# A vision tower with experts on eight cores: norm outputs written once, a third expert sum on GpSimd, new step lists

## The chip, the cores and the metric

One Trainium2 chip; the program runs on 8 of its cores, each on its own eighth of the images, with no exchange between them. The metric is the device time of one execution in microseconds, that of the slowest core, as the median of several runs. Engines are named as in the profile: PE is TensorE (PEld its weight loads), DVE is VectorE, ACT is ScalarE, POOL is GpSimd, SP is SyncE, which only issues transfers.

## What is computed

64 images of 3x224x224 are cut into 196 patches of 16x16 and embedded in 64 channels. Then come an attention with 8 heads and shared keys and values, a layer of 8 experts (top 2, relu), a linear attention with two softmaxes, its own MLP (gelu), and an MLP (tanh gelu) that is applied only to the 97 best of the 196 tokens of an image. Cut to what matters, the reference is

```python
h = einsum('bnk,ek->bne', patchify(x, 16), tok_W) + tok_b
h = h + attn8(layernorm(h))                     # softmax(q k / 8**0.5) v, then Wo
y = layernorm(h)                                # "m"
gate = y @ Wg.T + bg                            # top 2 of 8, softmax over the two
h = h + sum_e combine[..., e] * (relu(y @ W1[e].T + b1[e]) @ W2[e].T + b2[e])
x = layernorm(h)                                # "3"
z = layernorm(x)                                # "4", times ln1_g plus ln1_b
fx = x + linear_attention(z)                    # softmax of q over 4, softmax of k over tokens
x = fx + gelu(layernorm(fx) @ W1 + b1) @ W2     # "5"
y = layernorm(h + x)                            # "6" of h4 = h + x
out = h + x + y + scatter(top_tokens, router_weight * mlp(y))
```

## The kernel before

Each core takes 8 images as 4 pairs. A pair has 392 tokens; in the token-major form they lie as 98 partitions by 4 groups of 64 channels, in the channel-major form as 64 or 128 partitions by 392 columns. There are no loops over the pairs in the code that the engines run: each engine has one hand-written list of steps, `for step, *at in (...)`, each with its pair and part, and runs it strictly in order; every step waits on semaphores for what it reads. So a step that waits holds everything behind it in its engine's list. The order of the lists is the order of the work.

The stages of a pair, with the names that matter below:

- Embedding and first attention: `tok_part` (embedding matmuls, fed by the transfer x_px), `h0_turn`, LayerNorm "a", `setup_a`, `setup_biases` (which needs the weights pack_late), scores, exps, `weigh_v`, out_proj.
- LayerNorm "m" on GpSimd: `norm_apply` (lines 440 to 450) subtracts the mean, then multiplies by rstd twice, into two copies side by side, y_n of [98, 4, 2, 64]. `turn_norm` (line 602) turns the 128 columns with one transpose for each of four groups, so that both copies lie on partitions 0 to 63 and 64 to 127. `hi_part` (line 985, ScalarE) rounds all 128 rows into x_in; `lo_part` (line 1283, VectorE) replaces rows 64 to 127 by the remainder. High and low part then make one matmul with 128 rows.
- Experts: `ff1`, relu, `ff2`; `weigh` (line 1357, VectorE) makes the products prod (printed as prob) of a pair's four pairs of experts with the combine weights; `sum_experts` (GpSimd, line 459) adds parts 1 and 2 to part 0; `moe_out` (PE, line 786) adds what is left, two parts, and turns them by matmuls with an identity:

```python
pe.wait_ge(S["prod_sum"], 2 * j + 2)
for g in range(G):
    for ep in (0, EP - 1):
        last = mm(bank[2][0:CH, g * C:(g + 1) * C], prod[j % 2][:, ep, g_cols(g)], ident2[:, :],
                  start=(ep == 0), stop=(ep == EP - 1))
```

- Linear attention: norms "3" and "4" (`norm_apply` on VectorE, lines 1514 to 1529; "4" writes n3 in two copies, 98x512), `turn_l1`, `lo_l1`, `l1_k` (waits for the low part), up to `add_fx`.
- The two MLPs: norms "5" and "6", `ln_apply` (line 1271, four tensor_scalar steps, each 98 by 2 copies of 64), `turn_l2`, `turn_l3`, then matmuls, gelu, and the choice of tokens; on GpSimd the powers (`rstd_pow`, lines 433 and 438), the base sums (`base_mlp`, `base_ffn`, `base_attn`) and the last steps of a pair.
- Fillers: `idle_front`, `idle` and `idle_end` (lines 724 to 737) issue matmuls on data that nobody reads. The list has 43 of them before the first attention and 42 in the last part.

A VectorE or PE instruction written in a helper shows the helper's line: 519 is every matmul, 606 a turn, 1176 every tensor_tensor, 1280 the applies. Buffers named prob are reused for the experts' products, pack_experts for y_n.

## Time and profile before

| what | value |
|---|---|
| median of 3 runs | 257.61 us (255.58 to 258.65) |
| the profiled execution | 259.28 us, its span 257.5 us |
| spans of the 8 cores | 257.5, 251.2, 253.1, 250.4, 255.8, 253.3, 253.1, 253.8 us |
| mean granted clock of the cores | 0.941, 0.982, 0.961, 0.982, 0.947, 0.961, 0.961, 0.961 |
| busy on core 0 | PE 239.4 us (93%), VectorE 194.4, ScalarE 148.4, GpSimd 60.4 |

The span runs from a core's first to its last instruction; the profile shows core 0, the slowest. The granted clock is the TensorE clock that the chip allowed, 1.00 for 2.4 GHz and 0.5 for 1.2 GHz. A busy PE is not PE at its peak, since a matmul at half clock counts as busy for twice as long.

### The profile page before, as it was taken

What the parts mean: (1) busy time and instruction counts of PE and PEld (TensorE: products, weight loads), DVE (VectorE), ACT (ScalarE), POOL (GpSimd) and SP (SyncE); (2) the same over time, 40 slices, a digit from 0 to 9 for tenths busy, and PEclk for the clock granted to TensorE, in tenths of its full rate; (3) what the DMA queues carried; (4) which work ended last, traced back from release to release, by engine and by line L of the source; (5) the groups of instructions that cost most, each with busy time, mean ns of one, the idle gap of its engine ahead of it and who ended that gap; (6) DMA issues with size and microseconds to landing.
All of it is one profiled execution on the core that took longest, in us unless ns stands there. A gap on an engine that the chain in (4) does not pass through costs nothing.

```text
span 257.5 us, 5811 instructions; the slowest of 8 cores (250.4 to 257.5 us)
## 1 busy us (share of the span) xinstructions
PE 239.4 (93%) x2085; PEld 175.6 (68%) x2085; DVE 194.4 (75%) x628; ACT 148.4 (58%) x458; POOL 60.4 (23%) x93
## 2 busy tenths in 40 slices
...
PEclk9999999999999999999999999999999559658997
...
GB/s 127 289 338 253 151 18 0 108 155 73 78 95 43 151 104 50 55 34 202 84 169 20 127 1 53 77 3 125 3 0 1 3 0 0 0 3 0 1 31 35
DMA packets 12541, 19.69 MB, mean 76 GB/s; under 512 B 2456, under 2 KB 9792, under 8 KB 11872
## 3 DMA queue, kind: packets, MB, share of 16 engines
q1 hardware_dynamic: 12512, 19.31, 27.4%
...
q14 instruction: 12, 0.10, 0.1%
...
## 4 chain that ended last, share of the span: by engine, by line
PE 60%; DVE 23%; issue 5%; POOL 4%; DMA 4%; ACT 2%; POOLq 0%; SPq 0%; DVEq 0%
PE bank L519 48%; DVE pack_experts L1280 5%; PE bank L656 3%; DMA x_px<-comb_scratch 3%; PE bank L683 3%; PE bank L606 3%; POOL rstd L433 2%; PE bank L658 2%; DVE prob_t L1451 2%; DVE y_a L1280 1%; DVE nmax L1296 1%; DVE prob L1363 1%; DVE st L1256 1%; DVE x L1280 1%; DVE above L1176 1%
## 5 line engine op out<-in xcount | busy, mean ns | idle before, releaser
L1002 ACT ACTIVATE prob<-bank,nmax 98x196 f32<-98x196 f32 x128 | 52.9, 429 | 16.1 <-DVE nmax L1296 15.6
L1055 ACT ACTIVATE hid<-bank,pack_late 128x392 f32<-128x392 f32 x64 | 34.2, 583 | 19.6 <-PE bank L519 19.3
L1296 DVE TENSOR_REDUCE nmax<-bank 98x2 f32<-98x392 f32 x64 | 34.3, 555 | 3.8 <-PE bank L519 3.3
L519 PE MATMUL bank<-x_a,g_sb 64*98 64x196 f32 x256 | 28.4, 340 | 0.9 <-ACT prob L1002 0.5
L1002 ACT ACTIVATION_READ_ACCUMULATOR prob<-bank,nmax 98x1 f32 x128 | 26.8, 210 | 0.0
L519 PE MATMUL bank<-x_in,w_hi 128*128 128x392 f32 x64 | 24.7, 386 | 0.4 <-DVE ctx_sb L1176 0.4
L519 PE MATMUL bank<-prob_t,v_tok 98*64 98x392 f32 x128 | 24.4, 502 | 0.4 <-DVE prob_t L1306 0.4
L433 POOL TENSOR_TENSOR rstd<-ve,pack_attn 98x4 f32<-98x4 f32 x12 | 12.4, 1031 | 51.7 <-DVE ve L1262 51.7
L519 PE MATMUL bank<-hid,pack_experts 128*64 128x392 f32 x128 | 23.5, 501 | 0.7 <-DVE prob L1363 0.7
L519 PEld LDWEIGHTS bank<-x_a,g_sb 64*98 64x98 f32 x256 | 19.5, 162 | 6.0 <-issue 5.0
L656 PEld LDWEIGHTS bank<-pack_tok,prob 64*98 64x98 f32 x256 | 17.2, 123 | 8.2 <-ACT prob L1002 4.0
L1306 DVE COPY prob_t<-bank 98x512 f32<-98x512 f32 x32 | 21.5, 672 | 1.5 <-PE bank L656 1.5
L519 PE MATMUL bank<-x_in,w_lo 128*128 128x392 f32 x64 | 21.7, 339 | 0.0
L656 PE MATMUL bank<-pack_tok,prob 64*98 64x64 f32 x256 | 20.1, 218 | 0.5 <-ACT prob L1002 0.4
L433 POOL TENSOR_TENSOR rstd_a<-ve_a,pack_attn 98x4 f32<-98x4 f32 x4 | 4.1, 1014 | 68.6 <-DVE ve_a L1262 68.6
L658 PE MATMUL bank<-pack_tok,prob 34*98 34x34 f32 x256 | 17.9, 212 | 0.0
L1176 DVE TENSOR_TENSOR x_in<-bank,x_in 64x392 fp32r<-64x392 f32 x16 | 9.1, 570 | 9.9 <-ACT x_in L988 9.6
L433 POOL TENSOR_TENSOR rstd_m<-ve_m,pack_attn 98x4 f32<-98x4 f32 x4 | 4.1, 1013 | 52.2 <-DVE ve_m L1262 52.2
L658 PEld LDWEIGHTS bank<-pack_tok,prob 34*98 34x98 f32 x256 | 15.8, 125 | 0.0
L519 PEld LDWEIGHTS bank<-hid,pack_experts 128*64 128x64 f32 x128 | 8.4, 136 | 10.7 <-issue 8.5
L519 PEld LDWEIGHTS bank<-x_in,w_hi 128*128 128x128 f32 x64 | 12.1, 188 | 5.2 <-issue 2.8
L519 PE MATMUL bank<-pack_late,ctx_r 128*98 128x64 f32 x128 | 15.1, 282 | 0.4 <-ACT ctx_r L1097 0.2
(190 smaller groups left out, 524.7 us busy)
## 6 DMA issues: line engine op xcount, KB each, us to landing
...
pack_late<-in_late_dram SPq DMA_DIRECT2D x1, 1277.5 KB, 13.5
...
```

What stands on the lines that cost most here:

```text
L433: nc.gpsimd.tensor_tensor(rstd[n][j][:, :], ve[n][j][:, :], half[:, :], ALU.pow).then_inc(S[f"pow_{n}"], 1)
L519: return nc.tensor.matmul(o, l, r, start=start, stop=stop)
L606: last = nc.tensor.transpose(o[:, g_cols(g)], y[:, g, 0:2 * C], ident[0:CH, 0:CH])
L656: upper = nc.tensor.transpose(bank[1][0:CH, k * UP:(k + 1) * UP], p[0:UP, 4 * hh + q, cols], ident[0:UP, 0:UP])
L658: lower = nc.tensor.transpose(bank[6][0:CH, k * DOWN:(k + 1) * DOWN], p[UP:CH, 4 * hh + q, cols], ident[UP:CH, UP:CH])
L683: last = nc.tensor.transpose(bank[7][0:CH, q * 128:(q + 1) * 128], ctx_t[:, q * CH:(q + 1) * CH], ident[:, :])
L1002: last = nc.scalar.activation(prob[c][0:CH, n * TOK:(n + 1) * TOK], bank[b][0:CH, i * TOK:(i + 1) * TOK], ACT.Exp, bias=nmax[c][:, n:n + 1 ...
L1055: nc.scalar.activation(hid[:, ep % 2, q % 4, :], ff1_bank(j, q)[:, 0:PAIR], ACT.Relu, bias=b1_c[:, q:q + 1]).then_inc(S["relu_done"], 1)
L1176: return V.tensor_tensor(o, x, y, op)
L1280: last = V.tensor_scalar(o, x, mv[n][j][:, g, 0:1], rstd[n][j][:, g:g + 1], ALU.subtract, ALU.mult)
L1296: V.tensor_reduce(nmax[c][:, n:n + 3:2], bank[slot_banks("q", j, s // 2)[k % 2]][0:CH, 0:PAIR].rearrange("p (n t) -> p n t", n=2), AX_X, A ...
L1306: V.tensor_copy(turned(u % 2, hh)[:, :, :, 0:UP], fresh(bank[1], UP)).then_inc(S["pt_dve"], 1)
```

## The change

Five outputs of norms are written once: "m", "5" and "6" into a y_n of [98, 4, 64], "4" into 64 columns and one of ones. A turn takes 64 columns to 64 partitions ("a" keeps its 128), ScalarE rounds 64 rows, and VectorE reads rows 0 to 63 and writes rows 64 to 127. Pairs 0 to 2 do three sums on GpSimd, and their `moe_out` takes one part; pair 3 stays as it was. All five lists are in a new order, with 23 fillers for 43 in the front and 33 for 42 in the last part. The changed code apart from the lists:

```diff
-LN = {"a": 1, "m": 2, "3": 1, "4": 1, "5": 1, "6": 1}
+LN = {"a": 1, "m": 1, "3": 1, "4": 1, "5": 1, "6": 1}
+SUMS = EP - 1
-        y_n = [w1_done[0:CH, 2 * G * C * j:2 * G * C * (j + 1)].rearrange("p (g d c) -> p g d c", g=G, d=2) for j in range(NP)]
+        y_n = [w1_done[0:CH, G * C * j:G * C * (j + 1)].rearrange("p (g c) -> p g c", g=G) for j in range(NP)]
-        n3 = per_pair("n3", [CH, G, 2 * C + 1])
+        n3 = per_pair("n3", [CH, G, C + 1])
@@ norm_apply on GpSimd @@
-                for k in range(2):
-                    tt(y_n[j][:, :, k, :], centred[:, :, :], scale, ALU.mult).then_inc(S["ln_m"], 1)
+                tt(y_n[j][:, :, :], centred[:, :, :], scale, ALU.mult).then_inc(S["ln_m"], 1)
@@ sum_experts @@
-                    pool.wait_ge(S["prod_sum"], 2 * j + ep - 1)
+                    pool.wait_ge(S["prod_sum"], SUMS * j + ep - 1)
...
-            def turn_norm(y, o, ln, j, ready):
+            def turn_norm(y, o, ln, j, ready, wide=C):
-                    last = nc.tensor.transpose(o[:, g_cols(g)], y[:, g, 0:2 * C], ident[0:CH, 0:CH])
+                    last = nc.tensor.transpose(o[0:wide, g_cols(g)], y[:, g, 0:wide], ident[0:CH, 0:CH])
@@ moe_out @@
-                pe.wait_ge(S["prod_sum"], 2 * j + 2)
+                parts = (0, EP - 1) if j == NP - 1 else (0,)
+                pe.wait_ge(S["prod_sum"], SUMS * j + (2 if j == NP - 1 else SUMS))
-                    for ep in (0, EP - 1):
+                    for ep in parts:
@@ hi_part, lo_part @@
-                nc.scalar.activation(x_in[j][:, :], src[:, 0:PAIR], ACT.Copy).then_inc(S[hi], 1)
+                nc.scalar.activation(x_in[j][0:C, :], src[0:C, 0:PAIR], ACT.Copy).then_inc(S[hi], 1)
-                tt(x_in[j][C:128, :], src[C:128, 0:PAIR], x_in[j][C:128, :].bitcast(F32),
+                tt(x_in[j][C:128, :], src[0:C, 0:PAIR], x_in[j][0:C, :].bitcast(F32),
@@ norm_apply on VectorE: "4", then "5" ("6" alike) @@
-                    tt(n3[j][:, :, 0:2 * C].rearrange("p g (k c) -> p g k c", k=2),
-                       x3[j][:, :, :].unsqueeze(2).to_broadcast([CH, G, 2, C]),
-                       rstd["4"][j][:, :].unsqueeze(2).unsqueeze(3).to_broadcast([CH, G, 2, C]),
+                    tt(n3[j][:, :, 0:C], x3[j][:, :, :], rstd["4"][j][:, :].unsqueeze(2).to_broadcast([CH, G, C]),
-                    ln_apply(n, j, lambda g: fx[j][:, g, :], lambda g: y_n[j][:, g, :, :], "l2_xt", j)
+                    ln_apply(n, j, lambda g: fx[j][:, g, :], lambda g: y_n[j][:, g, :], "l2_xt", j)
@@ the list of TensorE, its first line @@
-                    (idle_front, 6), (idle_front, 6), (idle_front, 5), (tok_part, 0, 0, 2), (tok_part, 0, 2, 4),
...
```

VectorE in the transition from the experts to the last part, before. The prob rows are products of pair 3 (from bank 3, bank 2, bank 3: parts 1, 2 and 3), pack_experts<-fx1 is the apply "5" of pair 1, x_in2 the low part of pair 2, ctx_sb0 the sum h4 of pair 0, and pack_experts<-ctx_sb0 the apply "6" of pair 0.

```order
L1363 SCALAR_TENSOR_TENSOR prob0<-bank3,pack_late,g_sb1 128x392
L1280 TENSOR_SCALAR pack_experts<-fx1,mv_51,rstd_51 98x128 x4
L1176 TENSOR_TENSOR x_in2<-bank0,x_in2 64x392
L1176 TENSOR_TENSOR ctx_sb0<-bank5,base0 98x256
L1256 BN_STATS st_60<-ctx_sb0 98x6 x4
L1259 BN_AGGR mv_60<-st_60 98x2 x4
L1262 TENSOR_SCALAR ve_60<-mv_60 98x4
L1405 TENSOR_REDUCE kmax2<-prob_t0 32x2
L1363 SCALAR_TENSOR_TENSOR prob0<-bank2,pack_late,g_sb1 128x392
L1280 TENSOR_SCALAR pack_experts<-ctx_sb0,mv_60,rstd_60 98x128 x4
L1363 SCALAR_TENSOR_TENSOR prob0<-bank3,pack_late,g_sb1 128x392
```

The same place after; the lines of the code have moved up by four.

```order
L1359 SCALAR_TENSOR_TENSOR prob0<-bank3,pack_late,g_sb1 128x392
L1172 TENSOR_TENSOR x_in2<-bank0,x_in2 64x392
L1172 TENSOR_TENSOR ctx_sb0<-bank5,base0 98x256
L1252 BN_STATS st_60<-ctx_sb0 98x6 x4
L1255 BN_AGGR mv_60<-st_60 98x2 x4
L1258 TENSOR_SCALAR ve_60<-mv_60 98x4
L1276 TENSOR_SCALAR pack_experts<-fx1,mv_51,rstd_51 98x64 x4
L1401 TENSOR_REDUCE kmax2<-prob_t0 32x2
L1276 TENSOR_SCALAR pack_experts<-ctx_sb0,mv_60,rstd_60 98x64 x4
L1359 SCALAR_TENSOR_TENSOR prob0<-bank2,pack_late,g_sb1 128x392
L1359 SCALAR_TENSOR_TENSOR prob0<-bank3,pack_late,g_sb1 128x392
```

The low part of pair 2 and the sum of pair 0 moved ahead of the apply "5" of pair 1, and the product of part 2 moved behind the apply "6" of pair 0.

GpSimd from the sums of pair 2 (prob1) to the first sum of pair 3 (prob0), before. rstd_50 is the power for norm "5" of pair 0, rstd_32 and rstd_42 those of norms "3" and "4" of pair 2, base the base sum of a pair's MLP (two rows each), x3b1 that of the linear attention of pair 1.

```order
L463 TENSOR_TENSOR prob1<-prob1 128x392 x2
L433 TENSOR_TENSOR rstd_50<-ve_50,pack_attn 98x4
L433 TENSOR_TENSOR rstd_32<-ve_32,pack_attn 98x4
L469 TENSOR_TENSOR base0<-h,fx0 98x256
L471 TENSOR_TENSOR base0<-base0,pack_late 98x256
L438 TENSOR_TENSOR rstd_42<-ve_42,pack_attn 98x4
L483 TENSOR_TENSOR x3b1<-x31,pack_late 98x256
L433 TENSOR_TENSOR rstd_51<-ve_51,pack_attn 98x4
L463 TENSOR_TENSOR prob0<-prob0 128x392
L469 TENSOR_TENSOR base1<-h,fx1 98x256
L471 TENSOR_TENSOR base1<-base1,pack_late 98x256
```

The same place after.

```order
L463 TENSOR_TENSOR prob1<-prob1 128x392 x2
L434 TENSOR_TENSOR rstd_50<-ve_50,pack_attn 98x4
L463 TENSOR_TENSOR prob1<-prob1 128x392
L469 TENSOR_TENSOR base0<-h,fx0 98x256
L471 TENSOR_TENSOR base0<-base0,pack_late 98x256
L434 TENSOR_TENSOR rstd_32<-ve_32,pack_attn 98x4
L439 TENSOR_TENSOR rstd_42<-ve_42,pack_attn 98x4
L483 TENSOR_TENSOR x3b1<-x31,pack_late 98x256
L469 TENSOR_TENSOR base1<-h,fx1 98x256
L471 TENSOR_TENSOR base1<-base1,pack_late 98x256
L434 TENSOR_TENSOR rstd_51<-ve_51,pack_attn 98x4
L463 TENSOR_TENSOR prob0<-prob0 128x392
```

The third sum of pair 2 has come in behind the power rstd_50, and the base sums of pairs 0 and 1 now stand ahead of the powers rstd_32 and rstd_51.

TensorE from its start, before: x_in3 into bank2 are the fillers of the front, x_px0 the embedding of pair 0, h_t0 its turn, pack_attn the first of the weights' set-up.

```order
L519 MATMUL bank2<-hid 128x392 x4
L519 MATMUL bank2<-x_in3 128x392 x17
L519 MATMUL bank0<-x_px0,pack_tok 64x196 x8
L519 MATMUL bank2<-x_in3 128x392 x6
L519 MATMUL bank0<-x_px0,pack_tok 64x196 x4
L519 MATMUL bank2<-x_in3 128x392 x6
L598 MATMUL bank0<-pack_tok,h_t0 98x128 x2
L519 MATMUL bank2<-x_in3 128x392 x3
L519 MATMUL bank1<-pack_attn 128x64
```

The same place after.

```order
L519 MATMUL bank2<-hid 128x392 x4
L519 MATMUL bank2<-x_in3 128x392 x9
L519 MATMUL bank0<-x_px0,pack_tok 64x196 x12
L519 MATMUL bank2<-x_in3 128x392 x2
L594 MATMUL bank0<-pack_tok,h_t0 98x128 x2
L519 MATMUL bank2<-x_in3 128x392 x4
L519 MATMUL bank1<-pack_attn 128x64
```

Of the 32 fillers shown before, 15 are left; the embedding's twelve matmuls stand in one piece.

## Rows read from the trace of the kernel before

**Rows 1.** The span in 40 slices: granted clock of TensorE in tenths.

```profile
PEclk9999999999999999999999999999999559658997
```

**Rows 2.** Span and mean granted clock of cores 0, 3 and 5.

```profile
core 0: 257.5 us, clock 0.941
...
core 3: 250.4 us, clock 0.982
...
core 5: 253.3 us, clock 0.961
```

**Rows 3.** Windows, core 0: us, busy PE, PEld, DVE, ACT, POOL; granted clock; DMA.

```profile
24.00:118.00 94.00, 91.09 (x1103) 60.04 (x1100) 85.02 (x211) 72.50 (x307) 5.84 (x7) 1.00 0.30 85
118.00:187.00 69.00, 66.89 (x478) 48.14 (x477) 49.53 (x192) 41.55 (x92) 24.82 (x29) 1.00 0.33 74
187.00:200.00 13.00, 9.57 (x66) 5.79 (x65) 12.00 (x37) 7.19 (x15) 6.83 (x8) 1.00 0.00 1
200.00:257.50 57.50, 49.23 (x302) 45.01 (x302) 39.70 (x168) 23.31 (x38) 18.19 (x24) 0.74 0.03 8
```

**Rows 4.** Windows of the spells at half clock: two of core 0, then one of core 3.

```profile
199.50:213.50 14.00, 13.58 (x69) 12.84 (x70) 9.75 (x45) 4.26 (x7) 2.51 (x3) 0.51 0.01 1
220.00:234.00 14.00, 13.63 (x64) 13.06 (x65) 8.55 (x43) 6.20 (x10) 0.30 (x1) 0.51 0.00 1
...
193.50:197.00 3.50, 3.47 (x10) 1.49 (x12) 2.12 (x11) 2.40 (x5) 1.71 (x2) 0.51 0.01 2
```

**Rows 5.** Timeline, core 0, transition: start, us, engine, line, work, [idle before <- releaser].

```profile
187.66 0.41 DVE L1176 TENSOR_TENSOR fx<-bank,x3b 98x256 f32<-98x256 f32 x1
...
190.41 1.02 POOL L463 TENSOR_TENSOR prob<-prob 128x392 f32<-128x392 f32 x1
190.47 2.81 DVE L1280 TENSOR_SCALAR pack_experts<-fx,mv,rstd 98x128 f32<-98x128 f32 x4 [0.61 <-POOL rstd L433]
...
193.93 0.44 PE L519 MATMUL bank<-x_in,wqk_hi 128*128 128x392 f32 x1 [1.72 <-DVE x_in L1176]
...
196.73 2.48 DVE L1280 TENSOR_SCALAR pack_experts<-ctx_sb,mv,rstd 98x128 f32<-98x128 f32 x4
...
199.89 2.90 PE L519 MATMUL bank<-pack_late,prob 128*98 128x64 f32 x16 [1.71 <-DVE prob L1363]
```

**Rows 6.** Timeline, core 0: one moe_out and its successor; two undisturbed applies.

```profile
143.15 1.52 PE L519 MATMUL bank<-pack_late,prob 128*98 128x64 f32 x16
144.48 0.43 PE L519 MATMUL bank<-x_in,w_hi 128*128 128x392 f32 x1
...
165.79 0.98 DVE L1280 TENSOR_SCALAR x<-h,mv,rstd 98x64 f32<-98x64 f32 x4
...
177.95 1.11 DVE L1280 TENSOR_SCALAR pack_experts<-fx,mv,rstd 98x128 f32<-98x128 f32 x4
```

**Rows 7.** Groups by line and shape: count | busy us, mean ns | idle before, releaser.

```profile
L463 POOL TENSOR_TENSOR prob<-prob 128x392 f32<-128x392 f32 x8 | 8.2, 1025 | 12.4 <-DVE prob L1363 12.4
...
L450 POOL TENSOR_TENSOR pack_experts<-centred,rstd_m 98x256 f32<-98x256 f32 x8 | 4.9, 629 | 0.3
...
L1176 DVE TENSOR_TENSOR n<-x,rstd 98x512 f32<-98x512 f32 x4 | 2.8, 693 | 0.3
...
L606 PEld LDWEIGHTS bank<-pack_tok,pack_experts 98*128 98x128 f32 x48 | 5.3, 155 | 5.0 <-DVE pack_experts L1280 3.9 <-issue 0.6 <-ACT comb_t L1062 0.2
...
L656 PEld LDWEIGHTS bank<-pack_tok,prob 64*98 64x98 f32 x256 | 17.2, 123 | 8.2 <-ACT prob L1002 4.0
...
L1097 ACT ACT_TABLE_LOAD x6 | 7.7, 1283 | 0.1
```

**Rows 8.** Front, core 0: timeline of PE and SP; then transfers, median us to landing.

```profile
3.24 0.76 SPq L339 DMA_DIRECT2D pack_late<-in_late_dram  x1
...
15.75 1.51 PE L519 MATMUL bank<-x_in 128*128 128x392 f32 x7
...
pack_late<-in_late_dram SPq DMA_DIRECT2D x1, 1277.5 KB, 13.5
```

More of the change, by code:

```diff
@@ L425, in _ @@
             for j in range(NP):
[L426 removed]
+                for t, v in ((m_bd[j][:], 0.0), (q_t[j][:], 0.0), (m_wide[j][:], 0.0), (ql_wide[j][:], 0.0), (n3[j][:, :, C:C + 1], 1.0)):
                     nc.gpsimd.memset(t, v).then_inc(S["zeroed"], 1)
@@ L477, in base_ffn @@
                 pool.wait_ge(S["ln_6"], LN["6"] * (j + 1))
-                nc.gpsimd.tensor_tensor(base[j][:, :, :], y_n[j][:, :, 0, :], h4[j][:, :, :], ALU.add).then_inc(S["l3_base"], 1)
+                nc.gpsimd.tensor_tensor(base[j][:, :, :], y_n[j][:, :, :], h4[j][:, :, :], ALU.add).then_inc(S["l3_base"], 1)
             def base_attn(j):
@@ L815, in l1_g @@
                     for c in range(2):
-                        last = mm(chain[j][0:C + 1, 256 + m * 32:256 + (m + 1) * 32], n3[j][:, 2 * c + m, C:2 * C + 1],
+                        last = mm(chain[j][0:C + 1, 256 + m * 32:256 + (m + 1) * 32], n3[j][:, 2 * c + m, :],
                                   k_t[j][:, 2 * c + m, :], start=(c == 0), stop=(c == 1))
@@ L898, in turn_l2 @@
             def turn_l2(j):
-                turn_norm(flat(y_n[j]), chain[j], "ln_5", j, "l2_xt")
+                turn_norm(y_n[j], chain[j], "ln_5", j, "l2_xt")
             def turn_l3(j):
-                turn_norm(flat(y_n[j]), chain[j], "ln_6", j, "l3_xt")
+                turn_norm(y_n[j], chain[j], "ln_6", j, "l3_xt")
             def l1_qm(j):
@@ L961, in _ @@
-                    (turn_xm, 2), (ff1, 1, 1), (moe_out, 0), (ff1, 1, 2), (ff1, 1, 3), (ff2, 1, 0), (ff2, 1, 1),
-                    (ff1, 1, 4), (turn_l1, 0), (ff1, 1, 5), (gate_mm, 2), (ff1, 1, 6), (ff2, 1, 2), (ff1, 1, 7),
-                    (turn_gate, 2), (ff1, 2, 0), (l1_k, 0), (turn_xm, 3), (ff1, 2, 1), (ff2, 1, 3), (ff1, 2, 2),
-                    (gate_mm, 3), (moe_out, 1), (ff1, 2, 3), (l1_kt, 0), (ff2, 2, 0), (ff2, 2, 1), (ff1, 2, 4),
-                    (l1_g, 0), (turn_l1, 1), (ff1, 2, 5), (l1_qm, 0), (ff1, 2, 6), (turn_gate, 3), (l1_k, 1),
@@ L966, in _ @@
-                    (l1_mt, 0), (ff1, 2, 7), (l1_attn, 0), (ff1, 3, 0), (ff2, 2, 2), (ff2, 2, 3), (l1_kt, 1),
-                    (ff1, 3, 1), (moe_out, 2), (ff1, 3, 2), (l1_g, 1), (turn_l2, 0), (ff1, 3, 3), (l1_qm, 1),
-                    (ff1, 3, 4), (l2_in, 0, 0), (l1_mt, 1), (ff2, 3, 0), (l2_in, 0, 1), (l1_attn, 1), (ff1, 3, 5),
-                    (ff2, 3, 1), (turn_l1, 2), (ff1, 3, 6), (l2_out, 0), (ff1, 3, 7), (l1_k, 2), (ff2, 3, 2),
-                    (ff2, 3, 3), (turn_l2, 1), (l1_kt, 2), (moe_out, 3), (l1_g, 2), (l2_in, 1, 0), (l1_qm, 2),
@@ new lines, in _ @@
+                    (ff1, 0, 1), (turn_gate, 0), (ff1, 0, 2), (turn_xm, 1), (ff2, 0, 0), (ff1, 0, 3), (gate_mm, 1),
+                    (ff1, 0, 4), (ff2, 0, 1), (out_proj, 3, 0), (out_proj, 3, 1), (out_proj, 3, 2), (out_proj, 3, 3),
+                    (ff1, 0, 5), (h1_turn, 3), (ff1, 0, 6), (turn_gate, 1), (ff1, 0, 7), (ff2, 0, 2), (ff1, 1, 0),
+                    (ff2, 0, 3), (ff1, 1, 1), (turn_xm, 2), (ff1, 1, 2), (moe_out, 0), (ff1, 1, 3), (gate_mm, 2),
+                    (ff1, 1, 4), (ff2, 1, 0), (ff2, 1, 1), (ff1, 1, 5), (turn_gate, 2), (ff1, 1, 6), (ff2, 1, 2),
@@ new lines, in _ @@
+                    (ff1, 1, 7), (ff1, 2, 0), (turn_l1, 0), (turn_xm, 3), (ff2, 1, 3), (ff1, 2, 1), (l1_k, 0),
+                    (ff1, 2, 2), (gate_mm, 3), (ff1, 2, 3), (moe_out, 1), (ff1, 2, 4), (l1_kt, 0), (ff2, 2, 0),
+                    (ff2, 2, 1), (ff1, 2, 5), (l1_g, 0), (turn_l1, 1), (l1_qm, 0), (ff1, 2, 6), (turn_gate, 3),
+                    (ff1, 2, 7), (l1_mt, 0), (l1_k, 1), (ff2, 2, 2), (l1_attn, 0), (ff1, 3, 0), (l1_kt, 1),
+                    (ff2, 2, 3), (ff1, 3, 1), (l1_g, 1), (ff1, 3, 2), (turn_l2, 0), (ff1, 3, 3), (moe_out, 2),
@@ new lines, in _ @@
+                    (l2_in, 0, 0), (l1_qm, 1), (ff2, 3, 0), (l1_mt, 1), (l2_in, 0, 1), (ff1, 3, 4), (l1_attn, 1),
+                    (ff1, 3, 5), (ff2, 3, 1), (turn_l1, 2), (l2_out, 0), (ff1, 3, 6), (l1_k, 2), (ff1, 3, 7),
+                    (ff2, 3, 2), (ff2, 3, 3), (turn_l3, 0), (turn_l2, 1), (l1_kt, 2), (moe_out, 3), (l2_in, 1, 0),
+                    (l1_g, 2), (idle, 2, 7), (l2_in, 1, 1), (l1_qm, 2), (l2_out, 1), (idle, 1, 7), (l1_mt, 2),
+                    (l3_w, 0), (turn_l1, 3), (l1_attn, 2), (idle, 4, 7), (idle, 1, 7), (l1_k, 3), (idle, 4, 7),
```

327 lines of the change are left out of this document (159 added, 168 removed).

## The prediction

> **What bounds the kernel now.** I read the slices of the span first: the granted clock is full for two thirds of the run and drops to half in a few slices near the end [rows 1]. Then the cores: their spans differ by 7.1 us, and the longer ones have the lower mean clock [rows 2]. Then TensorE's busy time by stage on the slowest core [rows 3]. From 24 to 118 us (embedding and first attention) PE is busy 91.1 of 94.0 us and VectorE 85.0; from 118 to 187 (experts) PE is busy 66.9 of 69.0 and no other engine comes near. So up to 187 us the time is PE's, and there is little idle time to win: an edit pays only if it takes instructions off PE. From 187 to 200 this turns round: PE is busy 9.6 of 13.0, VectorE 12.0. After 200 PE looks busy again, but at a mean clock of 0.74.
>
> The spells at half clock are what separates the cores [rows 4]. Core 0 has two long ones of about 13.7 us (the windows are rounded outwards to half microseconds), at 199.5 and 220 us; core 3 has two short ones, 6.8 us together, the first of them shown. Against cold time (time at half clock) the spans go from 250.4 us at 6.8 to 257.5 at 27.4: 0.345 us of span for each cold microsecond. Core 5, with one long and one short spell (17.1 cold), lies at 253.3, where this line gives 253.9; it is one of four such cores. Part of a spell costs nothing, because PE would otherwise run fillers or wait there.
>
> What precedes the spells is in the timeline of the transition [rows 5]. VectorE's apply of the norm "5" of pair 1 took 2.81 us at 190.47, beside a GpSimd sum that started at 190.41. Behind it stood the low part x_in of pair 2, and PE waited 1.72 us for that at 193.93. Then the apply "6" of pair 0 took 2.48 us, behind it stood the last expert product, and PE waited 1.71 us at 199.89. The long spell starts there.
>
> **The change part by part.** The sum is made against the profiled execution: span 257.5 us, time 259.28, so 1.78 lie outside the span. That execution lies 1.67 above the median of the runs, 257.61.
>
> *Sums on GpSimd.* Three of the four moe_out steps lose 8 of their 16 matmuls. The step took 1.33 us from its start to the next operation's (143.15 to 144.48) [rows 6], so half is 0.66, and three of them 2.0 us off a PE that is the bound: −2.0. GpSimd pays three more sums of 1.025 us [rows 7] and saves four multiplies of 0.629 by writing the norm "m" once: +0.6 net on an engine that is busy 24.8 of 69 us [rows 3]. The new price is a wait: moe_out now needs the third sum, which can start only after the last product. Bounds: nothing, if PE has queued work to that point (the new list puts expert matmuls ahead of moe_out), and three whole sums, 3.1. I take 0.6, near the lower end, because GpSimd's sums wait for VectorE's products already (12.4 us over eight) and not the reverse.
>
> *Written and turned once.* The turns of m, 5, 6 and 4 load 64 columns in place of 128 as weights. A load of 98x128 takes 155 ns, one of 98 rows by 64 takes 123 [rows 7]; 64 loads make 2.0 us at most, but loads lie beside matmuls, and I take 0.4 on the path. The high and low parts handle the same 392 columns a row and stay at their durations. On VectorE an apply of four 98x128 took 1.11 us undisturbed (177.95) and one of four 98x64 took 0.98 (165.79) [rows 6]: halving the width gives 0.13, and for eight applies 1.0. That is small, since the instruction count stays. Halving the multiply n gives at most half of its 693 ns [rows 7], four times, while PE is the bound. Up to moe_out of pair 2: −2.0 − 0.4 + 0.6 = −1.8.
>
> *New order, transition.* VectorE now does the low part x_in2 ahead of apply "5" of pair 1; PE's wait of 1.72 hangs on that and should go. GpSimd does both base steps of pair 1 ahead of the power that apply "5" needs, so the apply comes later, when fewer 98x256 steps stand beside it. If apply "6" falls from 2.48 to about 1.4 (what a narrower one, half beside a GpSimd step, could take: an estimate between 0.98 and 2.48), that gives 1.1. Against it, the product of the third part now also stands behind apply "6", one operation of some 0.6 us (an estimate: half of the sum's 1.025, between the 0.41 of a 256-wide add and the 0.69 of n). What is late next is the same wait as now, for the last product: 1.72 + 1.1 − 0.6 = 2.2. The bounds are 0 (the waits only move) and 3.4 (both waits go, 1.72 + 1.71). I take −1.5, since what PE did not wait for before was done partly inside that idle time.
>
> *Front.* 20 of 43 fillers go; seven took 1.51 us [rows 8], so some 4.3 us of PE's work falls away. But the front ends when the weights of pack_late land: issued at 3.24, 13.5 us later, 16.75. What needs them starts behind the last fillers, at 15.75 + 1.51 = 17.26, less the overlap of the last matmul, about 17.2. Gain at most 0.4; I take −0.4. The cost is cover: PE idles some 4 us before 17 us where it was kept busy (rival 4).
>
> *Order elsewhere.* In the stretches up to 187 PE has 2.9 + 2.1 us of idle time in all [rows 3]; moves there can hide no more than that, and I take nothing, between −2.5 and +2.5. SP's late reads and writes keep their distance from the steps that need them. ScalarE gains one load of a gelu table (1.283 us [rows 7]); it is busy 23.3 of the last 57.5 us [rows 3], and that idle time hides it; at worst it costs its 1.3 us.
>
> *Tail.* Applies "5" and "6" of pairs 1 to 3 stand on the chain in the tail; halved widths give 0.13 each undisturbed, more beside GpSimd. I take −0.6, between 0 and −1.8 (one apply stretched as at 190.47 less, 2.81 − 0.98).
>
> *Sum.* −1.8 − 1.5 − 0.4 − 0.6 = −4.3 at equal clock. For the clock: of the two PE waits before the spells the first should go and the second stay in part. So I expect the slowest core to have about what cores 2, 5, 6 and 7 have now, 17.1 cold microseconds in place of 27.4: −10.3 × 0.345 = −3.6. 257.5 − 4.3 − 3.6 = 249.6 in the span, 251.4 with 1.8 around it. I add 0.6, one VectorE operation, for a wait that a wholly new order can bring: **252.0 us**, 2.8% below the profiled execution and 2.2% below the median.
>
> **Rivals.** *1. The long spells stay.* The clock fell after waits on several cores at once, and the tail has fewer fillers (33 for 42). Then only the work counts: 257.5 − 4.3 + 1.8 = 255.0, and 256.5 if the transition gives nothing. For it: one wait for the last product remains. Against: the first wait's cause is moved.
>
> *2. The spells go.* If no core has more than core 3's 6.8 us, its 250.4 is the base: 250.4 − 4.3 + 1.8 = 247.9. For it: two cores were there already; against: that needs all eight.
>
> *3. The third sums hold up PE.* GpSimd runs the sums in the stretch in which VectorE makes the products, and VectorE is stretched while GpSimd runs: 2.81 and 2.48 us [rows 5] where 1.11 is undisturbed [rows 6]. With the whole price of three sums, 3.1 more than in the forecast: 255.1. For it: the dependency is new in all three pairs. Against: GpSimd's idle time there. The Trainium skill ("SBUF — State Buffer", "Who interferes with whom") says that VectorE and GpSimd share one port pair, and that whoever issues first holds it for the whole instruction while the other blocks fully. By that rule each added sum can cost VectorE up to its own length, the same 3.1; the two stretched applies, 1.7 and 1.4 us over, agree.
>
> *4. The front turns cold: slower.* The clock falls here after PE stood idle [rows 4, 5]. The front loses 4.3 us of fillers, and the attention that follows is PE's own stretch (91.1 of 94.0), where half clock costs in full: a cold microsecond does half a microsecond's work, 0.5 us lost. A spell as long as the long ones, 13.7 us, costs 6.9: 252.0 + 6.9 = 258.9; with rival 1 as well, 255.0 + 6.9 = 261.9. The change is slower than 257.6 from (257.6 − 252.0) / 0.5 = 11.2 cold us on. For it: no other part of the run has lost as much cover. Against: PE has no waiting to do once the weights are there, and the lists put the new embedding matmuls together.
>
> That the narrow writes do not do what they say is left as a small case: VectorE's gain of 0.13 an apply could vanish, and nothing above changes by more than a microsecond.
>
> **How the numbers follow.** Forecast 0.40, rival 1 0.22, rival 2 0.15, rival 3 0.11, rival 4 0.12. The range, 247.0 to 257.5, holds rival 2 with 0.9 to spare, rivals 1 and 3 with the bounds of the transition and of the order, and leaves rival 4 out above. One per cent of the median, 2.6 us, is about what a measurement tells from no change: faster is below 255.0, slower above 260.2. The forecast (0.37 of its 0.40), rival 2 (0.15), half of rivals 1 and 3 less a little (0.14) make 0.66 faster. The other halves, a part of rival 4 near 258.9 and the forecast's rest make 0.24 the same; the colder part of rival 4 and mishaps of the order 0.10 slower.
>
> **What would show it.** Right: moe_out of pairs 0 to 2 at about 0.7 us from start to next; no PE wait over 0.5 us ahead of the first; l1_k of pair 2 with no wait on x_in; moe_out of pair 3 some 10.3 us after the add fx of pair 1 ends (188.07 to 199.89, 11.8, before [rows 5]), and 3.7 us earlier in the span, near 196.2; at most one long spell at half clock on the slowest core; a front at full clock. Wrong: a cold spell before 40 us (rival 4), two long spells behind 190 us (rival 1), or moe_out of pairs 0 to 2 waiting for GpSimd by a microsecond each (rival 3).

## The result, and the profile after

The changed kernel takes 245.57 us (median) beside 257.41 for the kernel before; the ratio is 0.956, with a 95% interval of 0.947 to 0.965. It is faster, as forecast, but by 12 us where 5.6 were forecast, and 1.4 us below the range. Now and then an execution of any of these kernels falls into a slower state (269.2 us here, once): ratios and intervals leave such executions out, medians do not. In the profiled execution the span of the slowest core is 243.7 us (core 7) for 257.5 (core 0).

The granted clock in the 40 slices of core 7 (compare [rows 1]): the loss now lies in the front, and the last third is at full clock up to the last slice.

```profile
PEclk9995799999999999999999999999999999999996
```

The cores (compare [rows 2]): they still differ by 6.0 us, now because of the front.

```profile
core 4: 237.7 us, clock 0.991
...
core 7: 243.7 us, clock 0.970
```

Four marks on TensorE, read as starts in the timelines, and the end of its last matmul divide the span. The last row is what stands behind that end.

| us | before, core 0 | after, core 7 | after, core 4 |
|---|---|---|---|
| start to first scores | 24.43 | 28.17 | 22.71 |
| scores to moe_out of pair 2 | 153.17 | 152.91 | 152.47 |
| moe_out of pair 2 to that of pair 3 | 22.29 | 16.06 | 16.03 |
| moe_out of pair 3 to the end of the last matmul | 52.75 | 41.60 | 41.64 |
| to the end | 4.86 | 4.96 | 4.85 |

So the gain lies behind 177 us, 17.4 us on the slowest cores, and 3.7 of it are given back in the front. The second and third rows are to be read together: the new list puts two ff1, l1_g and turn_l2 ahead of moe_out of pair 2, which before took 2.34 us behind it (178.92 to 181.26). At equal work the stretch from the scores to moe_out of pair 2 gained 2.6 us on core 7, the transition (from moe_out of pair 2 to that of pair 3) 3.9. Core 0 was the longest of the eight before in the first of these (152.4 to 153.2 us); between the medians of the cores it gained 2.3.

Windows over the transition, before and then after on core 0 (columns as in [rows 3]): PE's idle time there fell by 2.9 us (22.29 − 18.78 = 3.51 before, 0.59 now), its busy time by 3.3, of which the 2.34 moved out of the window, and VectorE has 5.9 us less work, some of it moved out too.

```profile
177.60:199.89 22.29, 18.78 (x134) 13.16 (x133) 20.27 (x70) 13.88 (x27) 11.19 (x14) 1.00 0.04 11
```

```profile
177.81:193.87 16.06, 15.47 (x111) 10.76 (x110) 14.38 (x60) 11.67 (x23) 9.74 (x12) 1.00 0.01 2
```

The timeline after, core 0, where [rows 5] stand for before: l1_k of pair 2 has no wait, the two applies take 0.98 and 0.96 us for 2.81 and 2.48, and moe_out of pair 3 has no wait over 0.5 us in front of it.

```profile
188.64 0.34 PE L519 MATMUL bank<-x_in,wqk_hi 128*128 128x392 f32 x1
...
189.85 0.98 DVE L1276 TENSOR_SCALAR pack_experts<-fx,mv,rstd 98x64 f32<-98x64 f32 x4
190.02 1.03 POOL L434 TENSOR_TENSOR rstd<-ve,pack_attn 98x4 f32<-98x4 f32 x1 [1.28 <-DVE ve L1258]
191.22 0.96 DVE L1276 TENSOR_SCALAR pack_experts<-ctx_sb,mv,rstd 98x64 f32<-98x64 f32 x4
...
193.87 0.56 PE L519 MATMUL bank<-pack_late,prob 128*98 128x64 f32 x4
```

A half moe_out takes 0.72 us from its start to the next operation's (1.33 in [rows 6]): 0.61 less, where 0.66 was worked out.

```profile
143.58 0.91 PE L519 MATMUL bank<-pack_late,prob 128*98 128x64 f32 x8
144.30 0.42 PE L519 MATMUL bank<-x_in,w_hi 128*128 128x392 f32 x1
```

Windows of core 7 and then core 4 after: in both PE is busy for 0.98 of the 2.0 us from 14 to 16, and then core 7 runs at half clock and core 4 does not. Behind 197 us core 7 has no long spell.

```profile
14.00:16.00 2.00, 0.98 (x6) 0.65 (x4) 1.81 (x6) 0.00 (x0) 0.86 (x1) 1.00 0.94 304
17.00:28.00 11.00, 11.00 (x54) 7.06 (x54) 1.62 (x9) 2.27 (x5) 0.00 (x0) 0.53 0.75 224
...
197.14:243.70 46.56, 35.98 (x289) 30.81 (x289) 37.59 (x169) 23.97 (x39) 19.69 (x25) 0.95 0.03 10
```

```profile
14.00:16.00 2.00, 0.98 (x9) 0.90 (x8) 1.46 (x5) 0.00 (x0) 0.00 (x0) 1.00 1.01 301
17.00:28.00 11.00, 10.58 (x109) 7.26 (x108) 5.32 (x25) 5.95 (x22) 0.00 (x0) 1.00 0.78 280
```

The hole is the wait for pack_late, 1.02 us on core 4 and 1.24 on core 7; before, fillers stood there and PE did not wait.

```profile
15.10 1.05 PE L519 MATMUL bank<-pack_late 64*128 64x1 f32 x8 [1.02 <-DMA pack_late<-in_late_dram]
```

```profile
16.22 0.94 PE L519 MATMUL bank<-pack_late 64*128 64x1 f32 x7 [1.24 <-DMA pack_late<-in_late_dram]
```

### The profile page after: what moved, and what is told of

It is laid out like the page before. It is cut to its first block, busy times and chain, and to the rows that moved or that the text cites. A ratio compares the mean times of both kernels' runs of the same rounds, so it can differ in the third digit from the quotient of the medians.

```text
span 243.7 us, 5708 instructions; the slowest of 8 cores (237.7 to 243.7 us)
## 1 busy us (share of the span) xinstructions
PE 226.1 (93%) x2032; PEld 158.8 (65%) x2032; DVE 184.3 (76%) x628; ACT 149.1 (61%) x459; POOL 61.9 (25%) x92
## 4 chain that ended last, share of the span: by engine, by line
PE 64%; DVE 21%; DMA 5%; issue 3%; POOL 2%; ACT 2%; SPq 1%; POOLq 0%; DVEq 0%; ACTq 0%
PE bank L519 50%; DMA pack_late<-in_late_dram 5%; PE bank L652 4%; PE bank L679 3%; DVE prob_t L1447 3%; PE bank L602 3%; DVE pack_experts L1276 2%; DVE x_in L1172 2%; PE bank L654 2%; DVE nmax L1292 2%; DVE st L1252 1%; POOL rstd L434 1%; DVE mv L1255 1%; DVE ql L1172 1%; DVE ctx_sb L1172 1%
## 5 line engine op out<-in xcount | busy, mean ns | idle before, releaser
L519 PE MATMUL bank<-prob_t,v_tok 98*64 98x392 f32 x128 | 24.5, 504 | 0.5 <-issue 0.5
L1302 DVE COPY prob_t<-bank 98x512 f32<-98x512 f32 x32 | 21.7, 679 | 2.2 <-PE bank L652 2.0
L463 POOL TENSOR_TENSOR prob<-prob 128x392 f32<-128x392 f32 x11 | 11.3, 1027 | 19.2 <-DVE prob L1359 19.0
L1008 ACT ACTIVATE prob_t<-bank 98x272 f32<-98x272 f32 x32 | 12.9, 404 | 4.1 <-PE bank L654 3.8
L519 PEld LDWEIGHTS bank<-prob_t,v_tok 98*64 98x64 f32 x128 | 8.0, 136 | 10.0 <-issue 9.3
```

The source lines that it names most:

```text
L463: nc.gpsimd.tensor_tensor(prod[j % 2][:, 0, :], prod[j % 2][:, 0, :], prod[j % 2][:, ep, :], ALU.add).then_inc(S["prod_sum"], 1)
L519: return nc.tensor.matmul(o, l, r, start=start, stop=stop)
L1008: nc.scalar.activation(turned(u % 2, hh)[:, :, :, UP:CH], fresh(bank[6], DOWN), ACT.Copy).then_inc(S["pt_act"], 1)
L1302: V.tensor_copy(turned(u % 2, hh)[:, :, :, 0:UP], fresh(bank[1], UP)).then_inc(S["pt_dve"], 1)
```

## The experiments

**Code or order.** Theory 1: the order of the lists made the gain. Theory 2: the narrow writes and the third sums made it. The first kernel is the changed one with the lists of before, the second the one before with the changed lists.

```diff
 # e1: lists of before, GpSimd's with the third sums, for pairs 1 and 2 likewise
+(sum_experts, 0, 2), (sum_experts, 0, 3),
 # e2: changed lists, GpSimd's without them, for pairs 1 and 2 likewise
-(sum_experts, 0, 3),
```

> The code of the change (norms written once, third sum on GpSimd for pairs 0 to 2, one-part moe_out) under the step lists of before; each third sum stands right behind the second one. Theory 1 (the new order made the gain, by taking away both waits of PE in the transition): only the work of the code counts, some 2 to 3 us, so a median of 254 to 256, the waits of PE ahead of l1_k of pair 2 and moe_out of pair 3 stay above 1 us each, and long spells at half clock stay behind 195 us. Theory 2 (the code made it, because narrow applies are not stretched by GpSimd): the two waits fall below 0.5 us, the time from moe_out of pair 2 to that of pair 3 falls from 22.3 to some 18, and the median is 250 or less.

> The new step lists with the code of before (norms written twice, two sums on GpSimd, two-part moe_out), without the third sums in the GpSimd list. Theory 1 (order): 247 to 249, that is the changed kernel plus the 2 to 3 us of work, with PE waits under 0.5 us ahead of l1_k of pair 2, and no long spell at half clock. Theory 2 (code): 252 or more, the applies of norms 5 and 6 in the transition stretched to 2 us and more, PE waiting over 1 us, long spells at half clock back.

Measured: 256.75 us for the code alone (258.05 before on the same chip; ratio 0.998, interval 0.994 to 1.002), just above the 254 to 256 expected, and 253.7 for the order alone: one execution at 249.5, three at 253.5 to 254.2, and no ratio. That median lies in theory 2's range, but the signs that theory 2 asked for in the transition are not in the trace (applies of 1.1 us, PE idle for 0.5 us in all); the front explains it at least in part, as its eight cores had between 3.4 and 17.1 us at half clock ahead of 45 us in the profiled execution. PE's waits ahead of l1_k of pair 2 and moe_out of pair 3 stayed with the code alone (1.21 and 1.60 us on core 0). Long spells behind 195 us stayed with it too (10.2 to 13.7 us on seven cores) and went with the order alone (3.4 at most), as theory 1 had it. Stretch by stretch, as medians of the cores without cold time in the stretch, with the lowest and highest; in the last row no core before and none of the code alone is free of it, so there the cores with at most 3.4 us stand:

| us | before | code alone | order alone | both |
|---|---|---|---|---|
| scores to moe_out of pair 3 | 174.7 (174.7 to 175.5) | 174.6 (173.8 to 175.3) | 172.2 (171.7 to 173.4) | 168.7 (168.4 to 169.0) |
| of that, the transition | 22.3 | 22.1 | 16.8 | 16.0 |
| moe_out of pair 3 to the end of the last matmul | 45.1 | 43.3 | 42.6 | 41.6 |

(Last row: before cores 1 and 3, and code alone core 3, each with 3.4 us at half clock; order alone core 6, both cores 3, 4 and 7, with none.) In the first row the code is worth nothing that stands out of the spread of the cores under the old lists, and 3.5 us under the new ones. One thing that ate it up under the old lists: moe_out of pairs 1 and 2 waited 0.30 and 0.55 us for the new third sum there, and at most 0.1 us in the changed kernel. Code alone, core 0:

```profile
176.34 0.91 PE L519 MATMUL bank<-pack_late,prob 128*98 128x64 f32 x8 [0.55 <-POOL prob L463]
```

What the order changed shows best in the groups of the applies "5" and "6", sixteen tensor_scalar each; before, code alone, order alone, after:

```profile
L1280 DVE TENSOR_SCALAR pack_experts<-fx,mv,rstd 98x128 f32<-98x128 f32 x16 | 7.5, 528 | 0.7 <-POOL rstd L433 0.6
L1280 DVE TENSOR_SCALAR pack_experts<-ctx_sb,mv,rstd 98x128 f32<-98x128 f32 x16 | 7.0, 494 | 0.9 <-POOL rstd L433 0.8
```

```profile
L1277 DVE TENSOR_SCALAR pack_experts<-fx,mv,rstd 98x64 f32<-98x64 f32 x16 | 6.9, 494 | 1.4 <-POOL rstd L434 1.4
...
L1277 DVE TENSOR_SCALAR pack_experts<-ctx_sb,mv,rstd 98x64 f32<-98x64 f32 x16 | 6.5, 468 | 0.9 <-POOL rstd L434 0.8
```

```profile
L1279 DVE TENSOR_SCALAR pack_experts<-fx,mv,rstd 98x128 f32<-98x128 f32 x16 | 5.5, 401 | 0.4 <-POOL rstd L433 0.4
...
L1279 DVE TENSOR_SCALAR pack_experts<-ctx_sb,mv,rstd 98x128 f32<-98x128 f32 x16 | 4.4, 335 | 1.2 <-POOL rstd L433 1.2
```

```profile
L1276 DVE TENSOR_SCALAR pack_experts<-fx,mv,rstd 98x64 f32<-98x64 f32 x16 | 4.0, 309 | 0.4 <-POOL rstd L434 0.4
...
L1276 DVE TENSOR_SCALAR pack_experts<-ctx_sb,mv,rstd 98x64 f32<-98x64 f32 x16 | 3.9, 305 | 1.2 <-POOL rstd L434 1.2
```

Eight applies fell from 14.5 to 7.9 us. Half the width under the old lists gives 1.1 of that; the order without it gives 4.6. Theory 1 holds for the larger part, and the two together give 0.9 more than the sum of each alone.

**The step that held PE.** The changed kernel with the old place of one VectorE step, and the kernel before with its new place.

```diff
 # e4, changed kernel
-(lo_l1, 2),
+(norm_apply, 1, "5"), (lo_l1, 2),
 # e7, kernel before
-(norm_apply, 1, "5"), (lo_l1, 2),
+(lo_l1, 2), (norm_apply, 1, "5"),
```

> The changed kernel with one step moved back: VectorE does the apply of norm 5 of pair 1 ahead of the low part of pair 2, as before. Theory 1 (this order is what held PE): the apply runs beside GpSimd's sum from 187.7 us and takes 1.4 to 2.8 us, PE waits 1.0 to 2.4 us ahead of l1_k of pair 2, moe_out of pair 3 comes 1 to 2 us later, and some cores fall to half clock there: 247 to 250. Rival (the place of the low part does not matter any more once the apply is narrow): PE waits under 0.7 us, 245 to 246.

> The kernel before with one step moved: VectorE does the low part of pair 2 ahead of the apply of norm 5 of pair 1. Theory (VectorE's chain with the two applies stretched beside GpSimd is the bound of the transition, and the wait of PE only stands in for it): the wait ahead of l1_k goes, the wait ahead of moe_out of pair 3 grows to some 2.9 us, moe_out of pair 2 to that of pair 3 is 0.6 us shorter, 21.7, and the applies stay at 2.4 to 2.9 us; a median within 1.5 of before. Rival (the prediction's step, that the first wait is worth its 1.72): 20.5 to 20.8 between the two moe_out, 255 or less.

In the changed kernel the step back costs 1.7 us: 17.75 between the two moe_out for 16.06, with PE waiting 1.29 us. The median, 250.61, is just above the expected range; in the profiled execution a core spent 20.5 us at half clock between 16 and 48 us, so it is no measure of this step. No long spell followed that wait on any core.

```profile
185.45 1.75 DVE L1276 TENSOR_SCALAR pack_experts<-fx,mv,rstd 98x64 f32<-98x64 f32 x4
...
187.84 0.45 PE L519 MATMUL bank<-x_in,wqk_hi 128*128 128x392 f32 x1 [1.29 <-DVE x_in L1172]
```

In the kernel before, the same move gives only 0.6 us: 21.7 between the two moe_out for 22.3, on all cores, and a median of 257.73 for 258.13 (ratio 0.996, interval 0.991 to 1.001). The wait ahead of l1_k is gone and that ahead of moe_out of pair 3 has grown from 1.71 to 2.33 us (2.9 was expected; another 0.67 came ahead of l1_kt). The applies stay long.

```profile
190.40 2.74 DVE L1280 TENSOR_SCALAR pack_experts<-fx,mv,rstd 98x128 f32<-98x128 f32 x4
...
195.99 2.48 DVE L1280 TENSOR_SCALAR pack_experts<-ctx_sb,mv,rstd 98x128 f32<-98x128 f32 x4
...
199.15 1.06 PE L519 MATMUL bank<-pack_late,prob 128*98 128x64 f32 x5 [2.33 <-DVE prob L1363]
```

So the transition of before is bound by VectorE's chain, and a wait of PE that is taken away without shortening that chain comes back in good part at the next meeting. All eight cores still fell to half clock there, for 10.2 to 13.7 us from 198 to 202 us on.

**GpSimd beside the apply.** The kernel before, with two of GpSimd's steps moved behind a power; VectorE's and PE's lists are as before.

```diff
-(rstd_pow, 1, "5"), (sum_experts, 3, 1), (base_mlp, 1), (rstd_pow, 0, "6"), (base_attn, 2), (sum_experts, 3, 2),
+(rstd_pow, 1, "5"), (rstd_pow, 0, "6"), (sum_experts, 3, 1), (sum_experts, 3, 2), (base_attn, 2), (base_mlp, 1),
```

> The kernel before with GpSimd's list changed in one place: the first sum of pair 3 and the base steps of pair 1 come behind the power of norm 6 of pair 0, so that nothing of 98x256 or 128x392 runs on GpSimd beside the apply of norm 5 of pair 1. VectorE's and PE's lists stay. Theory (an apply is stretched only by the wide GpSimd steps that run beside it): that apply takes 1.1 to 1.3 us in place of 2.81, the apply of norm 6 of pair 0, which now has the sums beside it, 2.3 to 2.9; moe_out of pair 2 to that of pair 3 20.4 to 20.9 in place of 22.3. The median falls by less than 2 us, since the long spells may stay. Rival (the apply is long for another reason, its order or its 128 columns): 2.4 us and more, 22 us or more between the two.

The apply "5" of pair 1 takes 1.12 us for 2.81, on 128 columns and at its old place. The apply "6", which now has both sums and the base sum x3b beside it, 2.9 us of wide steps, takes 2.93 (2.48 before). The time between the two moe_out is 21.05, 1.2 less, just above the 20.4 to 20.9 expected; PE's wait ahead of l1_k is gone, and that ahead of moe_out of pair 3 is 2.14 us. The median is 257.6 for 258.22, with spells of 10.2 us behind that wait on six cores. The theory holds, the rival falls.

```profile
190.15 1.12 DVE L1280 TENSOR_SCALAR pack_experts<-fx,mv,rstd 98x128 f32<-98x128 f32 x4 [0.61 <-POOL rstd L433]
...
194.64 2.23 POOL L463 TENSOR_TENSOR prob<-prob 128x392 f32<-128x392 f32 x2
194.70 2.93 DVE L1280 TENSOR_SCALAR pack_experts<-ctx_sb,mv,rstd 98x128 f32<-98x128 f32 x4
...
196.83 0.73 POOL L483 TENSOR_TENSOR x3b<-x,pack_late 98x256 f32<-98x256 f32 x1
```

**The third sums.** The changed kernel with two sums and a two-part moe_out for all pairs.

```diff
-SUMS = EP - 1
+SUMS = 2
-                parts = (0, EP - 1) if j == NP - 1 else (0,)
+                parts = (0, EP - 1)
 # and GpSimd's list without the third sums
```

> The changed kernel without the third sums on GpSimd: two sums and a moe_out of two parts for all pairs, norms written once, lists as changed. Theory (the sums are worth their half moe_out, 0.66 us three times, less the waits for the third sum): scores to moe_out of pair 3 some 1.5 to 2.0 us longer than in the changed kernel, 170.2 to 170.7, a median of 247 to 248. Rival (GpSimd's third sums cost PE or VectorE as much as they save): 168.7 and 245 to 246.

From scores to moe_out of pair 3: 169.96 us on core 4 (no cold time in the stretch), 1.46 more than core 4 of the changed kernel (168.50); the forecast had 1.4 (2.0 less 0.6 of waits). That is a little short of the 170.2 expected; between the medians of the cores without cold time it is 1.7 (170.4 for 168.7). Nearly all of it lies ahead of moe_out of pair 2: the transition takes 16.25 us with the full moe_out of that pair and 16.04 with the half one, because PE waits 0.53 us for a low part behind the half one and not behind the full one. The median of 251.35 is 3 us above what was expected; in the profiled execution two cores spent 13.7 and 17.1 us at half clock in the front, which is the likely reason; that cost is not shown to come from the sums.

**The waits and the clock.** The kernel before with fillers in PE's two waits of the transition, which are added work and move nothing.

```diff
+            def cover(n):
+                pe.wait_ge(S["l1_fx"], 2)
+                idle(n, CHAIN[1])
-(l1_k, 2),
+(cover, 10), (l1_k, 2),
-(moe_out, 3),
+(idle, 10, 7), (moe_out, 3),
```

> The kernel before with 20 more fillers, 10 ahead of l1_k of pair 2 and 10 ahead of moe_out of pair 3, in the two waits of PE of 1.7 us each; nothing else is moved. Theory (PE's idle time in these waits is what lets the clock fall at 199.5): no long spell from 195 to 214 on any core, moe_out of pair 2 to that of pair 3 unchanged at 22.1 to 22.6, later spells may stay, a median of 251 to 254. Rival (the clock falls for something else, or the spell costs little because VectorE sets the pace there): 256 to 259.

The long spell at 199.5, which five cores had before, is gone on every core; two cores have 6.8 us at half clock from 204 and 205 on. The two moe_out are 22.40 apart, 0.1 more than before. But the median is 256.65 for 258.13 (ratio 0.997, interval 0.992 to 1.002), in the rival's range: a spell at 217, behind later waits, now has 10 to 14 us on four cores (on two before), and the slowest core is one of them. Cores with one short spell of 3.4 us end at 248.9 to 250.3. The first spell goes as the theory has it, the gain does not come. Core 0:

```profile
195.00:203.50 8.50, 8.16 (x68) 6.07 (x64) 8.16 (x29) 5.13 (x10) 3.44 (x4) 1.00 0.01 3
203.50:211.00 7.50, 7.48 (x39) 6.83 (x39) 5.78 (x29) 2.05 (x4) 2.00 (x2) 0.54 0.00 0
217.50:231.50 14.00, 13.71 (x64) 13.14 (x65) 8.55 (x42) 6.27 (x10) 0.39 (x1) 0.51 0.01 1
```

**The front.** Three ways to fill the holes of the changed kernel, and a control, the changed kernel again, on the same chip as e10 and e12.

```diff
 # e3
-(idle_front, 4), (setup_biases,)
+(idle_front, 10), (setup_biases,)
 # e5: the 43 front fillers of before, in their places
 # e10: e12's last two lines, and 14 fillers ahead of the embedding, 8 ahead of setup_biases
 # e11: the changed kernel, unaltered
 # e12: e5, and
-(l2_out, 1), (idle, 1, 7), (l1_mt, 2),
+(l2_out, 1), (idle, 6, 7), (l1_mt, 2),
-(l3_w, 0), (turn_l1, 3),
+(l3_w, 0), (idle, 3, 7), (turn_l1, 3),
```

> The changed kernel with 10 fillers in place of 4 ahead of setup_biases, six more, some 1.3 us, in the place where PE waits 1.0 to 1.2 us for pack_late. Theory (this idle time is what lets the clock fall at 17 us on seven of eight cores): no spell at half clock before 40 us, the slowest core at 239 to 240 in place of 243.7, a median of 241 to 242.5. Rival (the clock falls for want of work over a longer stretch, or the spell costs nothing because the front waits for transfers anyway): spells at 17 to 28 us stay, or go without gain, 244 to 247.

> The changed kernel with the 43 front fillers of before in the places of before, all else as changed. Theory (holes in PE's work at 8 to 11 and 14 to 16 us let the clock fall, at 17 or at 33 us): PE busy without a hole from 4 to 24 us, no spell at half clock before 45 us on any core, scores starting at 24.5 to 25.5 on all cores, spans of 238.5 to 241, a median of 241 to 243. Rival (the fillers cost as much as they save, and spells come at 33 us all the same): 244 to 247.

> The changed kernel with fillers added only where PE waits: 14 for 9 ahead of the embedding, 8 for 4 ahead of setup_biases, 6 for 1 ahead of l1_mt of pair 2, 3 more ahead of turn_l1 of pair 3. Theory (holes of PE let the clock fall, and fillers inside a wait are free): scores at 23.0 to 24.5 on cores that stay warm, few spells before 45 us, none at 200 to 206, spans 237.5 to 241 and a median of 241.5 to 243.5. Rival (it needs PE without any hole in the front): spells at 17 or 33 us on several cores, 244 to 246.

> The changed kernel again, unaltered, on the chip of the two runs with more fillers, to compare them with. Both theories: 245 to 246.5, spells of 3 to 14 us at half clock from 16 us on most cores.

> The changed kernel with the 43 front fillers of before and the fillers of the last run behind 198 us (6 for 1 ahead of l1_mt of pair 2, 3 more ahead of turn_l1 of pair 3). Theory: no spell before 45 us, none at 200 to 206 us, spans 239 to 241, a median of 242 to 243.5, about 1 us under the run with the front fillers alone. Rival (the short spell behind 200 costs nothing, or the fillers delay what is on the path): 244 to 245.5.

| kernel | median us | ratio to before (interval) | us at half clock ahead of 45 us, by core |
|---|---|---|---|
| e3, 6 more fillers | 244.96 | 0.950 (0.941 to 0.958) | 10.2, 6.8 on two cores, none on six |
| e5, 43 fillers | 244.51 | 0.952 (0.945 to 0.958) | none |
| e10, 32 fillers, and 8 behind 198 us | 245.14 | 0.952 (0.944 to 0.960) | 3.4 to 10.2 on four cores |
| e11, changed kernel again | 248.23 | 0.962 (0.956 to 0.968) | 6.8 to 13.7 on seven cores |
| e12, 43 fillers, and 8 behind 198 us | 243.56 | 0.943 (0.938 to 0.949) | none |

Fillers in the wait for pack_late alone (e3) cleared six cores, but the median lies in the rival's range, since the slowest core sets the time. Core 1 fell at 33 us there, behind holes of 0.42 and 0.21 us that the warm cores have too; what set it off is not shown. All 43 (e5) cleared all cores, but PE then comes to the weights pack_late at 16.9 to 18.2 us for 15.1 to 16.3 in the changed kernel: the scores start at 24.5 to 25.9 us for 22.7 on its warm core, and the median misses the expected 241 to 243 and lies in the rival's range as well. Fillers only in the waits (e10) start the scores at 23.6 to 23.8 on four cores and lose that on the others: the rival's side. e3 and e5 were measured on other chips than the control, and the changed kernel itself came out at 245.57 and 248.23, so what they gain over it in time is not shown; only e10 and e12 stand beside it on one chip.

Behind 198 us the cold time went as expected: the control has 3.4 to 6.8 us at half clock between 200 and 212.5 on six cores, e10 and e12 none. e12 is the best of all: 243.56, at the upper end of what was expected, against 248.23 for the changed kernel on the same chip, with intervals that do not meet, and cores between 239.2 and 240.5 us. How much of that the eight late fillers give is open: from moe_out of pair 3 to the end of the last matmul e12 takes 41.6 to 41.7 us on all cores, e5 without them 41.6 to 42.0, the control 41.6 to 42.7. The control itself came out 1.7 us over its expected range and 2.7 over the first measurement; its fronts were colder, 6.8 to 13.7 us on seven cores for 3.4 to 10.2. The slices of e12, slowest core:

```profile
PEclk9999999999999999999999999999999999999996
```

## Why the prediction was right or wrong, step by step

**What bounds the kernel: right up to 187 us, incomplete behind it.** PE is the bound up to there. In the transition the prediction saw VectorE busy for 12.0 of 13.0 us [rows 3], but it priced the edit by PE's waits.

**Sums on GpSimd: right.** Forecast −1.4 with the waits, measured −1.46 on core 4 and −1.7 between the medians (e8). In the changed kernel the third sums held nobody up (0.1 us at most ahead of a moe_out), and rival 3 falls; under the old lists they did, by up to 0.55 us.

**Order elsewhere: right.** Nothing was taken for it. The order alone takes 155.4 us from the scores to moe_out of pair 2, of which 2.3 are work moved in; that leaves 153.1 for 152.6 before.

**Written and turned once: too small.** The forecast had 0.4 on the path ahead of pair 3. Between the order alone (172.2) and e8 (170.4), which differ by this edit alone, it is 1.8 us, and 1 us more in the tail is the code's. 0.5 of it can be seen: in the order alone PE waits 0.52 us for GpSimd's second multiply of a norm "m" (core 0, at 156.15), and in e8 that wait is gone. Where the rest comes from was not tried. The load that the prediction priced at 123 ns is one of 64 rows by 98 columns (64x98 in [rows 7]) and not the reverse; loads of 98x64 took 111 to 113 ns after, so the saving on loads was 2.9 us at most and not 2.0.

**Transition and applies: the step that failed.** "Halving the width gives 0.13" is right (0.13 an apply without GpSimd beside it, the code alone). But the prediction took the stretching beside GpSimd for a matter of one apply, worth 1.1, and let the second wait of PE stay in part. Six of the eight applies stood stretched before (1.5 to 2.8 us), and the new lists took the wide GpSimd steps from beside nearly all of them: 4.6 us less on VectorE's chain by the order, 6.6 with the narrow writes. So both waits went. At equal work the transition gained 3.9 us for a forecast of 1.5; the order alone gives 3.2 of it. PE's idle time fell by 2.9, inside the bound of 3.4 that counted its two waits; the rest is work, of which 0.6 is the half moe_out of pair 2 that the forecast had booked under the sums. The argument that part of the waits' time was already used is refuted by the rows: PE has 0.59 us of idle time left there, and moe_out of pair 3 starts 9.1 us after the end of the add fx of pair 1, for 11.8 before and 10.3 forecast (core 0).

**The clock: wrong with it.** One long spell was expected to stay on the slowest core, because one wait was; from 190 us to the last matmul none is longer than 3.4 us in the profiled execution, and core 7 has none, as rival 2 had it. That makes 7.6 us (52.75 on core 0 against 45.1 on core 3 of the kernel before, with 27.3 and 3.4 us cold in the stretch) for a forecast of 3.6, the largest miss of all. That PE's idle time in the two waits let the clock fall is borne out by e6 for the first spell. One of the two can be enough or not: with the wait of 1.29 us ahead of l1_k in e4 no core had a long spell, with the wait ahead of moe_out of pair 3 alone, 2.33 us in e7 (0.67 more ahead of l1_kt) and 2.14 in e9, eight and six cores did. Why the second long spell of core 0, at 220, went as well was not tried by itself.

**The tail: too small, cause in part open.** 0.6 was forecast; from 45.1 us (core 3, with 3.4 at half clock) to 41.6 on core 7 it is 3.5. Its five applies fell from 8.0 to 4.9 us, but PE's idle time only from 6.1 to 5.6: most of the gain is PE's busy time, with nine fillers fewer, turn_l3 of pair 0 moved ahead and no cold time. Core 3 before and core 7 after:

```profile
200.33:245.45 45.12, 39.06 (x302) 34.34 (x302) 38.21 (x164) 23.25 (x38) 16.83 (x22) 0.96 0.02 6
```

```profile
197.14:238.74 41.60, 35.98 (x289) 30.81 (x289) 36.43 (x164) 23.97 (x39) 18.35 (x23) 1.00 0.02 6
```

**The front: rival 4's mechanism, at a quarter to three quarters of its size.** Seven of eight cores fell to half clock at 17 to 33 us, for 3.4 to 10.2 us, although PE stood idle ahead of 17 us for only 1.2 to 2.8 us where the prediction had some 4. From setup_biases to the scores core 4 took 7.61 us and core 7, with 10.2 cold, 11.95: 0.43 us for a cold microsecond (0.5 forecast), and nothing is recovered later. The −0.4 forecast for a warm front was −1.7 on core 4, since its weights landed at 15.1 us and not at 16.75. The rival's price was right, but the gain behind it was so large that the sum stayed faster.

In all, with the measured sizes taken from the pairs of runs named above:

| term, us | forecast | measured |
|---|---|---|
| sums on GpSimd | −1.4 | −1.7 |
| written and turned once | −0.4 | −1.8 |
| new order, transition | −1.5 | −3.2 |
| order elsewhere | 0 | +0.5 |
| front, slowest core | −0.4 | +3.7 |
| tail | −0.6 | −3.5 |
| clock behind 190 us | −3.6 | −7.6 |

The measured terms add up to −13.6 of the −13.8 by which the spans of the slowest cores differ. The direction and the prices of single steps held. What failed is the reach of the moved GpSimd steps: they freed nearly all applies and not one, so both waits went, and the long spells with them; against that the front turned cold, which the forecast had left to a rival. That the front's loss brings the sum nearer to the forecast is luck; without it the miss would have been larger.
